# A transformer layer on one core: the keys' store behind the shift rows, a weight piece behind them, the first keys ahead of the wait for queries

### What is the reference?

```python
qkv = x @ Wqkv + bqkv
q, k, v = jnp.split(qkv, [D, D + KV], axis=-1)
...
scores = jnp.einsum('bqhd,bkhd->bhqk', q, k) / HD
prob = jax.nn.softmax(scores, axis=-1)
out = jnp.einsum('bhqk,bkhd->bqhd', prob, v).reshape(b, s, D)
return out @ Wout + bout
...
wq_gu = ternary_quant(w_gate_up)          # groups of 64: sign * scale, in bf16
gate, up = jnp.split(jnp.einsum('bsd,hd->bsh', x, wq_gu), 2, axis=-1)
hn = rms_norm(_silu(gate) * up)
return jnp.einsum('bsh,dh->bsd', hn, ternary_quant(w_proj))
...
x = L0_attn_x
x = _layernorm(x + _L0_attn_ref(x, ...), axis=-1)
x = _layernorm(x + _L0_ffn_ref(x, ...), axis=-1)
```

### Which lines change?

SP issues an element's store of keys at the end of slot 5 of its eight, behind the shift rows of the element before, and no longer at the head of slot 4; the first element's store stays where it was. For the first element the keys are stacked ahead of the wait for the saved queries. VectorE splits the second half's shift rows ahead of a piece of weights, where both fall into one slot.

```diff
--- before.py
+++ after.py
@@ -34,6 +34,7 @@
 PROJ_Q = 2
 PROJ_K = 4
 SAVE_Q = 2
+SAVE_K = 5
 STACK_QK = 3
 STACK_REST = 8
 MAX0 = 9
@@ -462,6 +463,12 @@
                         q_dram[st.par, c // 2, half * D // 2:(half + 1) * D // 2].rearrange("(h d) t -> d h t", d=HD)
                     ).then_inc(q_stacked[half][st.par], 16)
 
+            def save_keys(st):
+                sp_wait(k_lo, st.count(1, 1))
+                sp_wait(k_stacked[st.par], st.count2(64, 0))
+                sp.dma_start(k_dram[st.par].rearrange("a p t -> p a t"), k_p[:].bitcast(F32)
+                             ).then_inc(k_saved[st.par], 16)
+
             def stack_keys(st):
                 sp_wait(k_saved[st.par], st.count2(16, 16))
                 for c in range(4):
@@ -470,20 +477,17 @@
                         k_dram[st.par, c % 2].rearrange("(g d) t -> d g t", d=HD)).then_inc(k_stacked[st.par], 16)
 
             def slot(n):
-                if st := keys(n):
-                    sp_wait(k_lo, st.count(1, 1))
-                    sp_wait(k_stacked[st.par], st.count2(64, 0))
-                    sp.dma_start(k_dram[st.par].rearrange("a p t -> p a t"), k_p[:].bitcast(F32)
-                                 ).then_inc(k_saved[st.par], 16)
+                if n.it is None and n.t == PROJ_Q:
+                    save_keys(Step(0, 0, None))
                 if st := n.once(LOAD_RES):
                     sp_wait(r1_done, st.count(1, -1))
                     sp.dma_start(res[:, st.par], x[st.seq()].rearrange("(t p) d -> p t d", p=P)
                                  ).then_inc(res_loaded[st.par], 16)
                 if (st := n.once(STACK_QK)) and not (st.it is None and st.b == 1):
+                    if st.it is None and st.b == 0:
+                        stack_keys(st)
                     sp_wait(q_saved[st.par], st.count2(16, 16))
                     sp_wait(exp_scored, st.count(8, -12))
-                    if st.it is None and st.b == 0:
-                        stack_keys(st)
                     stack_queries(st, 0)
                     if st.it is None and st.b == 0:
                         stack_queries(st, 1)
@@ -533,6 +537,8 @@
                     else:
                         for group in range(P // BLOCK):
                             load_blocks(sp, st, group)
+                if (st := n.once(SAVE_K)) and (st.it is not None or st.b):
+                    save_keys(st)
 
             run_slots(sp, slot)
             for i in range(2):
@@ -996,10 +1002,10 @@
                     wait(dve, k_made, st.count(1, 0))
                     dve.transpose(xT[:].rearrange("p k t -> p (k t)"),
                                   xn[:, st.par].rearrange("p k n j -> p (k n j)")).then_inc(xT_made, 1)
+                if st := n.once(SHIFT_SPLIT[1]):
+                    shift_rows(n, st, 1)
                 if (c := piece(n, W_MAKE)) is not None:
                     tern_weights(c)
-                if st := n.once(SHIFT_SPLIT[1]):
-                    shift_rows(n, st, 1)
                 if st := n.once(MEAN_SQ):
 
                     wait(dve, sq_summed, st.count(1, 1))
```

### Where does the old version spend its time?

One profiled execution on the slowest core, in us unless ns is written; L12 is line 12 of the kernel. 1 busy time (PEld: TensorE's weight loads), 2 busy tenths in 40 slices (PEclk: granted clock), 3 DMA queues, 4 the chain that ended last, 5 costly groups with the idle time before them and its releaser, 6 DMA issues. The chain is left out here.

```text
span 554.0 us, 13500 instructions
## 1 busy us (share of the span) xinstructions
PE 518.9 (94%) x4128; PEld 439.8 (79%) x4128; DVE 438.1 (79%) x994; ACT 364.5 (66%) x738; POOL 332.8 (60%) x511
## 2 busy tenths in 40 slices
PE   5689889899999999999999999999999999999884
PEld 4687667688888888888888888888888888777773
DVE  6767778668888888878787878888888878875775
ACT  5554866367576767676767777676767775767653
POOL 4667466255566657564756656566566565656744
PEclk9989999899999999999999999999999999999997
DMA  7769464636261627252474647281827162010001
GB/s 237 135 150 126 88 100 86 96 78 108 61 123 61 129 36 154 33 147 57 108 97 106 96 95 106 79 122 58 130 34 152 12 148 56 22 41 1 20 21 38
DMA packets 77875, 49.15 MB, mean 89 GB/s; under 512 B 33408, under 2 KB 77824, under 8 KB 77824
## 3 DMA queue, kind: packets, MB, share of 16 engines
q1 hardware_dynamic: 76992, 48.00, 44.7%
q10 hardware_dynamic: 832, 0.53, 0.3%
HBM read 33.29 MB, written 14.68 MB: 87 GB/s over the span
## 5 line engine op out<-in xcount | busy, mean ns | idle before, releaser
L897 DVE TENSOR_REDUCE row_max<-short_ps 128x2 f32<-128x512 f32 x256 | 170.3, 681 | 37.4 <-PE short_ps L595 36.1
L1080 POOL TENSOR_TENSOR h_lo<-h_f,h_hi 128x256 fp32r<-128x256 f32 x116 | 85.6, 738 | 164.5 <-ACT h_hi L791 164.3
L819 ACT ACTIVATE probs<-exp_ps 128x1024 f32<-128x1024 f32 x128 | 130.7, 1021 | 38.1 <-PE exp_ps L604 37.7
L595 PE MATMUL short_ps<-k_st,q_st 65*128 65x256 f32 x512 | 108.1, 294 | 7.0 <-DVE row_max L897 3.0
L800 ACT ACTIVATE tanh<-ffn_ps 128x256 f32<-128x256 f32 x120 | 45.7, 381 | 91.2 <-PE ffn_ps L623 91.2
L595 PEld LDWEIGHTS short_ps<-k_st,q_st 65*128 65x128 f32 x512 | 87.7, 191 | 19.2 <-issue 3.6
L1085 POOL TENSOR_TENSOR sq_sum<-sq_sum,h_sq 128x256 f32<-128x256 f32 x111 | 83.1, 749 | 7.0 <-ACT h_sq L859 6.7
L623 PE MATMUL ffn_ps<-x1T_hi,wguT 128*128 128x256 f32 x480 | 80.7, 291 | 3.8 <-DVE h_f L980 3.6
L604 PE MATMUL exp_ps<-q_st,k_st 67*128 67x512 f32 x256 | 80.7, 397 | 3.1 <-DMA q_st<-shift_lo 2.7
L638 PE MATMUL down_ps<-wpT,h_hi 128*128 128x256 f32 x256 | 79.4, 333 | 4.0 <-DVE h_lo L886 2.9
L623 PE MATMUL ffn_ps<-x1T_lo,wguT 128*128 128x256 f32 x480 | 78.3, 286 | 0.0
(11 more groups left out here) (112 smaller groups left out, 809.5 us busy)
## 6 DMA issues: line engine op xcount, KB each, us to landing
q_st<-q_dram SPq DMA_DIRECT2D x128, 128.0 KB, 4.2
q_dram<-q_p SPq DMA_DIRECT2D x16, 512.0 KB, 3.0
k_st<-k_dram SPq DMA_DIRECT2D x64, 64.0 KB, 2.7
res<-in_L_attn_x_dram SPq DMA_DIRECT2D x16, 256.0 KB, 3.2
out_dram<-y_out SPq DMA_DIRECT2D x15, 256.0 KB, 3.0
xn<-in_L_attn_x_dram SPq DMA_DIRECT2D x52, 64.0 KB, 3.9
wgu_raw<-in_L_ffn_w_gate_up_dram SPq DMA_DIRECT2D x8, 256.0 KB, 6.7
k_dram<-k_p SPq DMA_DIRECT2D x16, 128.0 KB, 2.5
```

Source lines behind the costliest of these rows:

```text
L595: last = pe.matmul(bank[:, t * S:(t + 1) * S], q_st[0:PAD, st.par, head, t * P:(t + 1) * P], k_st[0:PAD, st.par, st.s % 4, :], start=True, ...
L819: act.activation(probs[:, st.s % 4], exp_ps[:], ACT.Exp).then_inc(exp_done, 1)
L897: dve.tensor_reduce(row_max[:, st.par, head * TT:(head + 1) * TT], short(n, f"max{i}")[:].rearrange("p (t k) -> p t k", t=TT), AX.X, ALU.m ...
L1080: pool.tensor_tensor(h_p[1][:, st.s % 4, :], h_f[:, st.s % 2, :], h_p[0][:, st.s % 4, :].bitcast(F32), ALU.subtract).then_inc(h_lo, 1)
```

### How long did it take before?

| what | value |
|---|---|
| time, median of 3 (lowest to highest) | 557.56 us (557.36 to 557.93) |
| the profiled execution: time, span | 555.97 us, 554.0 us |
| busy over the span: PE, DVE, ACT, POOL | 94%, 79%, 66%, 60% |
| PE busy in 90 to 100 us, 100 to 110, 110 to 120 | 7.53, 8.91, 10.00 us |
| granted clock in 90 to 100 us, 100 to 110, 110 to 120 | 1.00, 0.83, 1.00 |
| PE busy in 136 to 168 us, and in 424 to 456 | 32.00 us, 32.00 us |
| DVE busy in 60 to 70 us, and in 70 to 80 | 9.00 us, 8.94 us |
| wait before the first score matmul, at 27.79 us, for `q_st` | 2.16 us |
| wait before a projection at 80.38 us, for `shift_lo` of DVE | 1.05 us |
| store of keys (128 KB), one stack of keys (64 KB), of queries (128 KB): issue to landing, median | 2.5, 2.7, 4.2 us |

### What was expected?

TensorE was taken as busy without a gap in the loop, so only the first 125 us could change: -1.0 + 2.7 + 0.5 - 0.6 - 2.4 - 0.8 = -1.6 us, so 556.0 us, 8 times in 10 between 553.2 and 558.6.

### Did it help?

The kernel needs nearly the same time, 0.49% less.

| | median | runs |
|---|---|---|
| before | 557.32 us | 17 (554.15 to 560.49) |
| changed | 553.72 us | 17 (550.50 to 557.18) |

The ratio is 0.9951, 95% interval 0.9929 to 0.9974: 1.4 to 4.0 us faster. The profiled execution of the changed kernel took 552.55 us, its span is 550.6 us (before 555.97 and 554.0). Single runs scatter by 3 us either way, and the faster ones have the higher mean granted clock.

A forecast was written before the change was run, and what follows sets the result against it.

The forecast's parts named there:

- Where the change acts: Only in the start, the first 125 us; in the loop TensorE has no wait to lose, so nothing was expected there.
- Step one: At the start, first keys' stack loaded ahead of the wait for the queries: first score matmul earlier, 1.0 us gained.
- Step two: Second element's keys: store behind four query loads lands about 2.5 us later; 2.7 us lost, plus 0.5 us of clock.
- Step three: Slot 25: shift rows ahead of a weight piece, where TensorE waited 1.05 us and VectorE is 90% busy; 0.6 us gained.
- Step four: Shift rows split at 93.32 us, issued at once, not behind a store of keys: 2.4 us gained, 0.8 of clock.
- The clock: 0.5 us lost if it falls in the second element's keys wait; 0.8 us gained just after the shift rows.
- The forecast of a slower kernel: Second element's keys 3 us late, start, slot 25 and clock give nothing: near 559.0 us; chance of over 0.2% slower 0.14.

### Why was the prediction right in its direction, and where its terms were off?

The prediction was 556.0 us (553.2 to 558.6) from 557.56; measured were 553.72 us against 557.32 us, inside the range and on the forecast side, with 3.6 us gained between the medians (2.7 by the ratio) where 1.6 were forecast. The parts are priced below at equal clock: each kernel's mean time moved to one mean granted clock, by 0.52 us for each 0.001, with an error of 0.5 to 1 us on each difference.

**Main cause.** The gain, 2.1 us at equal clock, comes from the two small reorderings. The keys of the first element, stacked ahead of the wait for the queries, bring 1.6 us (that edit alone), and VectorE's shift rows ahead of the weight piece 0.7 us (alone); both together bring 2.3 us with the store of keys moved and 2.6 without. The store's move, the largest part of the diff, is worth nothing in sum: alone it changed the time by +0.2 us, and the whole change without it was 0.5 us faster at equal clock, neither clear of the error. It is two effects that cancel: from the third element on it gains 1.5 us, and the late keys of the second element cost 1.6 to 1.8 us. With just that element's store put back the kernel took 551.42 us. The ratios, which leave the clock in, don't show this split of the parts: by its own the store's move alone gained 2.0 us, in an interval from 0 to 4, and the first keys alone 1.2. The remaining 1.5 us between the medians (3.6 less 2.1) isn't seen at equal clock; it lies within the ratio's interval and I don't assign it to a part.

**Where the change acts: right.** It was said that the loop has no wait to lose; TensorE was busy 319.98 of 320 us there before, and 319.99 after.

**Step one, the first element's keys stacked ahead of the wait for its queries, 1.0 us gained: too small.** Alone they bring 1.6 us. The first score matmul, which had waited 2.16 us for the queries, ran without a wait 2.83 us earlier, 0.42 of which had been there before the change acts. By the profiles alone the size would stay open: in that of this edit alone the lead is down to 0.18 us at the wait for shift rows near 98 us. The term was SP's 1.74 us of issue time less 0.74 for contention between the transfers. The queries' loads were issued at 17.92 and no longer at 19.77, 1.43 us earlier beyond the 0.42, and nearly nothing of it was lost to contention.

**Step two, the second element's keys stored behind four query loads, 2.7 us lost and 0.5 of the clock: the mechanism right, the size too large.** The cost is 1.6 to 1.8 us at equal clock by two pairs of kernels, and 2.1 to 2.3 by their medians, which leave the clock in. The prediction let the store land later by its own time, and kept the stack's. But the stack got faster: its four loads took 2.3 us (median) to land, and 3.9 before, when they lay behind the query loads; the store, which lies behind them now, took 4.1 and not 2.5. Counted from the end of the shift rows' issue, the keys arrived 8.6 us later before (43.10 to 51.72) and 10.0 after (40.40 to 50.40), so 1.4 us were lost. As far as these landings show, the backlog is waited for once, by whichever transfer comes behind it: 1.7 us more for the store, 1.6 less for the stack. The Trainium skill's page "DMA: Bandwidth & Descriptors" (Queues, rings and completion order) says that each DMA engine consumes its descriptors in ring order, and these landings agree. The clock fell as feared, to 0.83 between 50 and 60 us after 1.00 before, but the late keys are not shown to be the reason: with the second element's store as before, the shift rows' split alone and the first keys alone also had 0.83 there, and the store's move from the third element alone 0.66.

**Step three, the shift rows split ahead of the weight piece at slot 25, 0.6 us gained: right.** The edit alone brings 0.7 us, and the wait of 1.05 us is gone.

**Step four, the shift rows issued ahead of the store of keys at slot 31, 2.4 us gained and 0.8 of the clock: too large, and the landing wrong.** The rows were issued at 92.08, 0.03 us after VectorE had them, and no longer 1.93 us behind it, as foretold. But TensorE still waited 1.78 us for them (2.47 before): the low row took 3.9 us to land and not 1.8. With the move from the third element alone, landing took 2.7 us and the wait was 0.53. The prediction took it that rows issued sooner land as much sooner. In the four kernels that store the keys ahead of these rows the low row landed in 1.8 us each time; in the four that store them behind it took 2.7, 3.0, 3.6 and 3.9 us. There the rows follow sooner on the query loads, and a store of keys and a residual load are issued right behind them. How soon they follow doesn't order the four: issued 1.5 us behind the loads the row took 3.0 and 3.9 us, and 3.3 us behind them 2.7 and 3.6. What slows the landing was not tried by itself. The whole effect of the move from there on is 1.5 us at equal clock. The sum came out near the truth because step two was too large by about as much as step four, and that is luck.

**The clock: right as a risk, not priced well.** TensorE ran at half clock behind the wait at 98 us before, and at full clock there after. It had half clock from 28 us before and from 38 and 52 us after, each time where the other kernel had full. So the two falls of either profile were moved, not removed: summed over the nine stretches of 10 us from 20 to 110 us, the granted clock is short of full by 0.35 before and by 0.34 after. The Trainium skill's page "TensorE: Matmul & The Clock Gate" (Part 1) says that an idle array is gated to 1.2 GHz and gets 2.4 GHz back once it has been busy; the windows around 98 us before and 50 us after agree. Which wait is followed by a fall differs between kernels whose waits are alike (behind 1.91 us at 37.46 in the changed kernel, none behind 1.90 us at 37.63 with the first keys alone). The scatter of 3 us either way goes with the mean clock; that it comes from the number of these falls is likely, but only one execution of each kernel has a profile.

**The forecast of a slower kernel** rested on keys 3 us or more late with nothing given back. That was half of what happened: 1.6 to 1.8 us were lost there, but the start and slot 25 gave 2.3 to 2.6.

### What carries over to other kernels?

When a transfer is moved behind others in one in-order issuer, read what now stands in front of it for every element, the first ones above all, where a special case (here four query loads in one slot) makes the queue longest; a rule that gains from the third element on can be paid for by the second. Price a wait for a DMA by its landing behind the backlog that is left, not by the moment of its issue. And where runs scatter by more than the parts that are to be told apart, compare at equal clock, check that the parts add up, and say what the unadjusted times show.

### What did the runs show of the hardware that was not expected?

The same 8 KB load of a shift row took 1.8 us to land where SP issued it 6 us behind 512 KB of loads and behind a store, and 3.9 us where it came 1.5 us behind the loads with the store at its heels. Over all eight kernels it was 1.8 us in each of the four with the store ahead, and 2.7 to 3.9 us in the four with the store behind. A store of 128 KB took 2.4 us, and 4.1 right behind 512 KB of loads (3.3 in another kernel).

Some 3 us at half clock followed on idle stretches of TensorE of 1.64, 1.84, 1.91, 2.16 and 2.47 us in these kernels; none followed on those of 1.09 us at 51.72 before and of 1.78 us at 96.57 after, nor on 1.90 us with the first keys alone and 2.04 us with the store's move alone. So no length of a single wait parts the two. Runs of one kernel differ by over 6 us between the fastest and the slowest, before and after the change alike, and their times follow the mean granted clock, 0.52 us for each 0.001.
